# One opening block for four, weights split by parts, and one matmul written as a transpose

**Profile.** One profiled execution on the slowest core, in us unless ns is written; L12 is line 12 of the kernel. 1 busy time (PEld: TensorE's weight loads), 2 busy tenths in 40 slices (PEclk: granted clock), 3 DMA queues, 4 the chain that ended last, 5 costly groups with the idle time before them and its releaser, 6 DMA issues. The chain is left out here.

```text
span 4183.4 us, 114465 instructions
## 1 busy us (share of the span) xinstructions
PE 3860.4 (92%) x44534; PEld 3092.5 (74%) x44534; DVE 2969.0 (71%) x5291; ACT 1910.8 (46%) x4558; POOL 2224.9 (53%) x2594
## 2 busy tenths in 40 slices
PE   4899999999999999999999997999997999799998
PEld 3677777777777777777777775888885554688887
DVE  3688888888888888888888885666554443665565
ACT  1455555555555555555555553323222333333232
POOL 0566666666666666666666664444432221244442
PEclk9899999999999999999999998999998998899999
DMA  1000000000000000000000001322220000232321
GB/s 48 2 12 12 3 12 12 2 12 12 3 12 12 2 12 13 3 12 12 12 3 12 2 3 35 100 92 79 94 62 28 1 1 1 74 101 84 88 78 61
DMA packets 61299, 127.60 MB, mean 31 GB/s; under 512 B 12376, under 2 KB 17368, under 8 KB 58592
## 3 DMA queue, kind: packets, MB, share of 16 engines
q1 hardware_dynamic: 60768, 120.29, 9.2%
HBM read 117.09 MB, written 3.16 MB: 29 GB/s over the span
## 5 line engine op out<-in xcount | busy, mean ns | idle before, releaser
L1529 POOL TENSOR_TENSOR f_il<-f_a,f_ih 128x512 fp32r<-128x512 f32 x264 | 342.6, 1298 | 642.8 <-ACT f_ih L1450 642.8
L835 DVE SCALAR_TENSOR_TENSOR a_bank<-d_raw,d_tabk,a_bank 128x512 f32<-128x512 f32 x768 | 570.5, 743 | 39.1 <-ACT a_bank L738 20.4
L1488 ACT ACTIVATE f_th<-f_bank 128x512 f32<-128x512 f32 x264 | 157.8, 598 | 740.5 <-PE f_bank L228 740.5
L1571 DVE SCALAR_TENSOR_TENSOR f_a<-f_th,f_bank 128x512 f32<-128x512 f32 x264 | 181.6, 688 | 375.2 <-ACT f_th L1488 375.2
L228 PE MATMUL f_bank<-f_xh,f_guh 128*128 128x512 f32 x1024 | 407.6, 398 | 0.0
L228 PE MATMUL f_bank<-f_xl,f_guh 128*128 128x512 f32 x1024 | 404.9, 395 | 0.0
L228 PE MATMUL f_bank<-f_xh,f_gul 128*128 128x512 f32 x1024 | 404.4, 395 | 0.0
L730 ACT ACTIVATE d_raw<-a_bank 128x512 f32<-128x512 f32 x256 | 153.4, 599 | 416.4 <-PE a_bank L228 416.4
L1410 PE MATMUL f_bank<-f_dph,f_il 128*128 128x256 f32 x1024 | 289.5, 283 | 0.0
L1410 PE MATMUL f_bank<-f_dph,f_ih 128*128 128x256 f32 x1024 | 287.8, 281 | 1.7 <-POOL f_il L1529 1.7
L1410 PE MATMUL f_bank<-f_dpl,f_ih 128*128 128x256 f32 x1024 | 289.3, 282 | 0.0
(11 more groups left out here) (306 smaller groups left out, 11497.7 us busy)
## 6 DMA issues: line engine op xcount, KB each, us to landing
f_wb<-f_held SPq DMA_DIRECT2D x512, 128.0 KB, 3.0
f_gur<-in_gu SPq DMA_DIRECT2D x16, 1024.0 KB, 6.2
a_wr<-in_w SPq DMA_DIRECT2D x16, 768.0 KB, 4.3
f_dpr<-in_dp SPq DMA_DIRECT2D x16, 512.0 KB, 7.6
a_wor<-in_wout SPq DMA_DIRECT2D x16, 256.0 KB, 4.6
x<-in_x SPq DMA_DIRECT2D x1, 2048.0 KB, 8.3
f_wb<-f_held SPq DMA_DIRECT2D x8, 256.0 KB, 3.6
out_x<-x SPq DMA_DIRECT2D x1, 2048.0 KB, 7.5
```

Of the source, the lines that this page charges most:

```text
L835: m = nc.vector.scalar_tensor_tensor(y, raw[:, blk, :, j - 1:j - 1 + P], tap(s.par, blk, j - 1), y, ALU.mult, ALU.add)
L1488: nc.scalar.activation(th[:, u.n % 2, :], bank[u.n % 2][:, :], ACT.Tanh, scale=0.5).then_inc(M["th"].handle, 1)
L1529: nc.gpsimd.tensor_tensor(il[:, u.n % IRING, :], a3[:, u.n % 2, :], ih[:, u.n % IRING, :].bitcast(F32), ALU.subtract).then_inc(M["il"].han ...
L1571: nc.vector.scalar_tensor_tensor(a1[:, two, :], th[:, two, :], 1.0, bank[two][:, :], ALU.add, ALU.mult).then_inc(M["a1"].handle, 1)
```

**Timings so far.**

| what | us |
|---|---|
| median of three runs | 4185.49 (4184.86 to 4187.77) |
| the profiled execution, its own time | 4185.21 |
| its span | 4183.4 |
| TensorE (PE) busy, share of the span | 3860.4, 92% |
| VectorE (DVE) busy | 2969.0, 71% |
| GpSimd (POOL) busy | 2224.9, 53% |
| ScalarE (ACT) busy | 1910.8, 46% |

**Reference program.**

```python
x = x + attn_a(layernorm(x))      # delta rule
x = x + ffn(layernorm(x))
x = x + attn_b(layernorm(x))      # causal softmax attention
x = x + ffn(layernorm(x))

def attn_a(h):
    qkvz = h @ W_qkvz             # per key head: q, k, two v, two z
    b, a = split(h @ W_ba)        # 32 + 32 columns
    q, k, v = silu(conv4(q, k, v)); q, k = l2norm(q) / sqrt(128), l2norm(k)
    g = -exp(A_log) * softplus(a + dt_bias); beta = sigmoid(b)
    for t in tokens:              # state is 128 x 128 for each value head
        state = state * exp(g[t])
        delta = (v[t] - k[t] @ state) * beta[t]
        state = state + outer(k[t], delta)
        out[t] = q[t] @ state
    return (rmsnorm(out) * norm_weight * silu(z)) @ W_out
```

**Change tried.** The load of the inputs, the layer norm with its transposes and the factors become one block, `opening`. The input comes in four loads, one for each sequence, and the statistics, the transposes and the projection go sequence by sequence. The projection's operands are exchanged: the weights are held and 512 tokens stream, so that the result has 64 rows of 512 tokens, and four transposes per sequence turn it back. The first head's weights are loaded and split inside the opening, and no longer at the start of `delta_rule`. In the factor chain the reciprocal's steps stand ahead of the wait for the logarithm, on a tile of their own.

```diff
-        norm_transpose(nc, "na_", core, core.x, TILES, xh, xl, bank[0:2])
-        factors(nc, core, xh, xl, tab, bank, wba_in, rows_in, taps_in)
+        opening(nc, core, xh, xl, tab, bank, x_in, cf_in, ch_in, wba_in, rows_in, taps_in, first_loads,
+                first_hi, first_lo, first_wo)
...
+                load_x(0)
+                sp.dma_start(core.cf[:, :, :], cf_in).then_inc(ld_cf, 16)
+                load_x(1)
+                sp.dma_start(wb[:, :, :], wba_in).then_inc(ld_w, 16)
+                sp.dma_start(rows[:, :, :], rows_in).then_inc(ld_w, 16)
+                load_x(2)
+                load_x(3)
+                sp.dma_start(tab[:, :, 6 * FACT:TABW], taps_in).then_inc(ld_taps, 16)
+                sp.dma_start(core.ch[:, :, :], ch_in).then_inc(ld_ch, 16)
+                first_loads(sp)
...
+                def project(b):
+                    tok = slice(b * SEQ, (b + 1) * SEQ)
+                    pe.wait_ge(s_lo, 2 * (b + 1))
+                    if b >= 2:
+                        pe.wait_ge(s_out, b - 1)
+                    three_pass(nc, bank[2 + b % 2][0:2 * NUM_V, :],
+                               [(wbh[:, k, :], wbl[:, k, :], xh[:, k, tok], xl[:, k, tok]) for k in range(KT)]).then_inc(s_mm, 1)
+
+                def back(b):
+                    pe.wait_ge(s_out, b + 1)
+                    for c in range(CHUNKS):
+                        at = c * 2 * NUM_V
+                        m = nc.tensor.transpose(bank[4 + b][:, at:at + 2 * NUM_V], bat[:, b, c * P:(c + 1) * P],
+                                                core.ident[0:2 * NUM_V, 0:2 * NUM_V])
+                    m.then_inc(s_back, 1)
+
+                pe.wait_ge(ld_cf, 16)
+                pe.wait_ge(w_lo, 1)
+                for b in range(BATCH):
+                    turn(2 * b)
+                    turn(2 * b + 1)
+                    if b:
+                        back(b - 1)
+                    project(b)
+                back(BATCH - 1)
                 pe.wait_ge(s_g, 1)
...
+                act.wait_ge(ld_w, 32)
+                nc.scalar.activation(wbh[:, :, :], wb[:, :, :], ACT.Copy).then_inc(w_hi, 1)
                 nc.scalar.activation(ea[:, :], rows[:, 0, :], ACT.Exp).then_inc(s_ea, 1)
+                for b in range(BATCH):
+                    high(2 * b)
+                    high(2 * b + 1)
+                    if b == 2:
+                        first_hi(act, 0)
+                    bring(b)
+                first_hi(act, 1)
...
+                measure(0)
+                dve.wait_ge(w_hi, 1)
                 nc.vector.tensor_tensor(wbl[:, :, :], wb[:, :, :], wbh[:, :, :].bitcast(F32),
-                                        ALU.subtract).then_inc(s_wl, 1)
+                                        ALU.subtract).then_inc(w_lo, 1)
+                measure(1)
+                normalize(0)
+                normalize(1)
+                for b in range(1, BATCH):
+                    if b + 1 < BATCH:
+                        measure(b + 1)
+                    low(2 * b - 2)
+                    normalize(2 * b)
+                    low(2 * b - 1)
+                    normalize(2 * b + 1)
+                    if b >= 2:
+                        spread(b - 2)
+                low(pairs - 2)
+                low(pairs - 1)
+                spread(BATCH - 2)
+                spread(BATCH - 1)
...
                 link(nc.vector.tensor_scalar(w, neg, 1.0, None, ALU.add))
+
+                link(nc.vector.tensor_scalar(less, w, -1.0, None, ALU.add))
+                link(nc.vector.tensor_scalar(y, less, 0.0, None, ALU.is_equal))
+                link(nc.vector.tensor_tensor(less, less, y, ALU.add))
+                link(nc.vector.reciprocal(less, less))
+                link(nc.vector.tensor_tensor(less, less, neg, ALU.mult))
                 dve.wait_ge(s_a, 2)
```

```diff
         def split_hi(act):
-            act.wait_ge(ld, 112)
-            nc.scalar.activation(wqh[:, :, :], wr[:, :, :], ACT.Copy).then_inc(s_hi, 1)
+            act.wait_ge(ld, 16)
+            nc.scalar.activation(cols(wqh, 0, 1), cols(wr, 0, 1), ACT.Copy).then_inc(s_hi, 1)
+            act.wait_ge(ld_v, 96)
             nc.scalar.activation(wvh[:, :, :], vr[:, :, :], ACT.Copy).then_inc(s_hi, 1)
+            nc.scalar.activation(cols(wqh, 1, NGRP), cols(wr, 1, NGRP), ACT.Copy).then_inc(s_hi, 1)
...
         def split_lo(pool):
...
             pool.wait_ge(s_hi, 1)
+            nc.gpsimd.tensor_tensor(cols(wql, 0, 1), cols(wr, 0, 1), cols(wqh, 0, 1).bitcast(F32), ALU.subtract).then_inc(s_lo, 1)
+            pool.wait_ge(ld_v, 96)
             nc.gpsimd.tensor_copy(causal_b[:, :], causal[:, :]).then_inc(s_lo, 1)
-            nc.gpsimd.tensor_tensor(wql[:, :, :], wr[:, :, :], wqh[:, :, :].bitcast(F32), ALU.subtract).then_inc(s_lo, 1)
             pool.wait_ge(s_hi, 2)
             nc.gpsimd.tensor_tensor(wvl[:, :, :], vr[:, :, :], wvh[:, :, :].bitcast(F32), ALU.subtract).then_inc(s_lo, 1)
+            pool.wait_ge(s_hi, 3)
+            nc.gpsimd.tensor_tensor(cols(wql, 1, NGRP), cols(wr, 1, NGRP), cols(wqh, 1, NGRP).bitcast(F32), ALU.subtract).then_inc(s_lo, 1)
...
                 def project_q(n):
...
-                    pe.wait_ge(s_lo, 6)
+                    if n <= 1:
+                        pe.wait_ge(s_lo, 4 if n else 2)
...
                     for t in range(CHUNKS):
-                        m = nc.tensor.matmul(mbank[:, t * P:(t + 1) * P],
-                                             rw[:, n % 2, t, :, :].rearrange("p h s -> p (h s)"), core.ident,
-                                             start=True, stop=True)
+                        m = nc.tensor.transpose(mbank[:, t * P:(t + 1) * P],
+                                                rw[:, n % 2, t, :, :].rearrange("p h s -> p (h s)"), core.ident)
...
+                fill()
                 power(0)
                 power(1)
                 split_lo(pool)
```

More of the change, by code:

```diff
@@ L118, in clear @@
     nc.all_engine_barrier()
[L121 to L139, removed]
@@ L142, in norm_transpose @@
[L142 to L218, removed]
@@ L246, in attn_a, with first_loads, first_hi, first_lo @@
         nwt = top.enter_context(nc.sbuf_tensor("a_nw", [P, 1], F32))
-        norm_transpose(nc, "na_", core, core.x, TILES, xh, xl, bank[0:2])
-        factors(nc, core, xh, xl, tab, bank, wba_in, rows_in, taps_in)
-        delta_rule(nc, core, top, xh, xl, tab, bank, wr, wh, wl, wor, wo, nwt, w_in, nw_in, wout_in)
-def factors(nc, core, xh, xl, tab, bank, wba_in, rows_in, taps_in):
+        w_loaded, wo_loaded, nw_loaded = (core.sem(top, "d_" + n) for n in ("w_loaded", "wo_loaded", "nw_loaded"))
+        early = {n: Mark(core.sem(top, "d_" + n), per) for n, per in dict(w_hi=2, w_lo=2, wo_ready=1, nw_ready=1).items()}
+        def first_loads(sp):
+            sp.dma_start(wr[:, :, :], w_in[0, :, :, :]).then_inc(w_loaded, 16)
+            sp.dma_start(nwt[:, :], nw_in).then_inc(nw_loaded, 16)
+            sp.dma_start(wor[:, :, :], wout_in[0, :, :, :]).then_inc(wo_loaded, 16)
+        part = lambda half: slice(4 * P, WCOLS) if half else slice(0, 4 * P)
+        def first_hi(act, half):
+            act.wait_ge(w_loaded, 16)
+            nc.scalar.activation(wh[:, :, part(half)], wr[:, :, part(half)], ACT.Copy).then_inc(early["w_hi"].handle, 1)
+        def first_lo(pool, half):
+            early["w_hi"].wait(pool, 0, half + 1)
+            nc.gpsimd.tensor_tensor(wl[:, :, part(half)], wr[:, :, part(half)], wh[:, :, part(half)].bitcast(F32), ALU.subtract
+                                    ).then_inc(early["w_lo"].handle, 1)
+        def first_wo(act):
+            act.wait_ge(nw_loaded, 16)
+            nc.scalar.activation(nwt[:, :], nwt[:, :], ACT.Copy, scale=0.5 * float(D) ** 0.5
+                                 ).then_inc(early["nw_ready"].handle, 1)
+            early["nw_ready"].wait(act, 0)
+            act.wait_ge(wo_loaded, 16)
+            nc.scalar.activation(wo[:, 0, :, :], wor[:, :, :], ACT.Copy, scale=nwt[:, 0:1]).then_inc(early["wo_ready"].handle, 1)
+        opening(nc, core, xh, xl, tab, bank, x_in, cf_in, ch_in, wba_in, rows_in, taps_in, first_loads,
+                first_hi, first_lo, first_wo)
+        delta_rule(nc, core, top, xh, xl, tab, bank, wr, wh, wl, wor, wo, nwt, w_in, wout_in,
+                   w_loaded, wo_loaded, nw_loaded, early)
+def opening(nc, core, xh, xl, tab, bank, x_in, cf_in, ch_in, wba_in, rows_in, taps_in, first_loads,
+            first_hi, first_lo, first_wo):
     with ExitStack() as ctx:
@@ L256, in factors @@
         sem = lambda name: core.sem(ctx, "f_" + name)
[L257 removed]
+        x = core.x
+        stats, mv, rstd = sb("stats", [P, TILES, 6]), sb("mv", [P, TILES, 2]), sb("rstd", [P, TILES])
+        xn = sb("xn", [P, 2, 2, HID])
         wb = sb("wb", [P, KT, 2 * NUM_V])
@@ L262, in factors @@
         ea = sb("ea", [P, NUM_V])
+        bat = sb("bat", [2 * NUM_V, BATCH, SEQ])
         ba = sb("ba", [P, 2, NUM_K, CHUNKS, BATCH, RATIO])
```

(127 more changed lines are left out.)

60 lines of the change are left out of this document (24 added, 36 removed).

**Outcome.** Faster: a run takes 1.0% less time than it did.

The kernel after takes 4141.51 us, median of four runs (4139.74 to 4142.0), against 4185.17 us for the kernel before, timed beside it. The ratio is 0.9896 with a 95% interval of 0.9879 to 0.9914. The profiled execution took 4141.74 us and its span is 4140.0 us. One execution of the kernel before, timed beside the first four experiments, fell in a slow state (12361.07 us) and is left out of the comparisons with them.

What follows compares the result with a forecast made beforehand. Where the change acts, serial chains were taken to hold the kernel, with four blocks in sequence and TensorE mostly waiting. Opening 36 + first projection 4 + spreads 7 = 47 us gave 4138 us, between 4125 and 4151.

Steps and rivals of the forecast that it cites:

- 36 us from the opening: Opening: sums spread earlier, no wait for the logarithm, first head's weights ready early; 27 + 1.5 + 7.5 = 36 us.
- 4 us from an earlier first projection of the softmax attention: Softmax attention: first projection waits only for the tokens' low parts, near 3188.5 in place of 3192.26; 4 us.
- 7 us from its spreads: Softmax attention: 16 spreads send 4 matmul instructions, not 8, 0.61 in place of 1.11 us; 8 us, of which 7 counted.
- the serial attention behind it absorbs nothing: Attention behind the opening: a serial chain of heads, so the opening's 36 us reach the end whole.
- The projection's sums ready near 35 us: Opening: sums for the factors spread near 35 us in place of 62.5 us; 27 us less.
- 7 us per quarter of the input: Opening: each quarter takes 7 us from about 7 us on, with VectorE's work and its waits for TensorE.
- 1.5 us from the factor chain: Factor chain: VectorE's wait for the logarithm goes, because the reciprocal runs under it; 1.5 us.
- 7.5 us from the first head's weights being ready: Attention's first matmul, at 89.59: no more wait for its weights to land and be split; 7.5 us.
- The opposite case: First attention: lower TensorE clock, 0.86 for 500 us more, costs about 60 us, 4198 us; chance of slower 0.01.

Runs made afterwards that it cites:

- the first four experiments: The kernel after with: softmax attention of before (4144.11 us); first head's weights late (4147.61 us); projection in old form (4149.93 us); statistics waiting for whole input (4143.38 us).

**Why the prediction was right, and which steps missed.**

The forecast was 4138 us, between 4125 and 4151 us, by 36 us from the opening, 4 us from an earlier first projection of the softmax attention and 7 us from its spreads. Measured were 4141.51 us against 4185.17 us: the opening carried it, and the 4 us didn't come.

**The main cause is the opening.** The delta rule's first matmul moved from 89.59 to 52.82 us, 36.8 of the 43.4 us by which the span shrank. With the new opening alone, and the old softmax attention, the kernel took 4144.11 us against 4183.1 us. The prediction's claim that the serial attention behind it absorbs nothing held to 1.05 us in this pair of traces, less than the scatter of that stage (last section).

**The projection's sums ready near 35 us: right** (34.02 us, 62.48 us before), by an estimated 7 us per quarter of the input. What carries it was seen only in part. The prediction spoke of the early statistics and of the overlap of the quarters. Two runs showed two large parts. With the statistics held until the whole input had landed, the sums were ready 6.2 us later and the delta rule's first matmul came 7.1 us later, though the median of the whole kernel grew by 1.9 us only. With the projection in its old form, tokens held and 64 columns streamed in 96 matmuls, that matmul came 12.75 us later and the median grew by 8.4 us, because TensorE turns the next sequence only behind the projection and VectorE waits for that: 14.7 us of waits in place of 4.8 us. The exchange of the operands was left unpriced in the prediction, and it is the larger of the two. With the old form one sequence follows another after 8.9 us, with the new one after 5.1 to 6.6 us, and the rest of the time goes to the first steps and the last. So the 7 us met the sum without a working behind them, which is in part luck. The rest was not taken apart.

**1.5 us from the factor chain, by VectorE's wait for the logarithm: too much.** The wait went, but the chain from the sums to the last exponential became only 0.63 us shorter. Its first addition reads two tiles from SBUF and took 1.33 us, starting inside a 1.26 us split of the weights on GpSimd; with the weights split later it took 0.69 us, and the chain became 1.32 us shorter. The matmuls near the chain's end took another 0.22 us more than before. The Trainium skill's page "SBUF — State Buffer", section "SBUF: two separate sides", says that VectorE and GpSimd share a port pair, which one of them holds for a whole instruction, also against a VectorE operation with two inputs in SBUF. The two durations agree: the addition ended 0.55 us after the split, somewhat less than the 0.69 us that it takes alone.

**7.5 us from the first head's weights being ready: right.** The gap from the last exponential to the first matmul shrank from 8.30 to 0.62 us, and with the weights loaded and split late again the first matmul came 7.5 us later than in the kernel after.

So the opening's 36.8 us are 28.5, 0.6 and 7.7 us, where 27, 1.5 and 7.5 us were put: that the sum met 36 us is also two misses that cancel.

**4 us from the first projection of the softmax attention: this step failed.** The projection did come 4.7 us sooner. But TensorE's clock then stayed at 0.50 for 23 us, where before it had risen after 3.5 us, and the first subtraction of maxima came 0.7 us later than before, counted from the block's first load. The same 110 matmul records of that stretch kept TensorE busy for 31.55 us in place of 26.13 us, with 7.5 us of idle time in both. With this part of the change alone the kernel took 0.9996 of the time (0.9987 to 1.0006). With matmuls added while TensorE was idle ahead of that projection, the stretch behind it shrank from 39.06 to 33.55 us, the length before the change. The prediction read the gain at the place where a wait ends, and not where the next stage ends. The Trainium skill's page "TensorE: Matmul & The Clock Gate", section "What's actually happening", says that the engine runs at 1.2 or at 2.4 GHz, and that the point of change differs between runs of one kernel. The two levels agree with the rows. A differing point shows here too, among kernels with the same instructions in this place: in five traces with the new splitting and no added matmuls the clock rose 14.6 to 23.1 us behind the first projection. But the stretch took 38.4 to 39.1 us in all five, and 33.6 us in the two with the old splitting, where the clock rose after 3.5 us. Why the same six matmuls bring the clock up in one order and not in the other was not settled.

**7 us from the spreads: the mechanism was right, its size wrong.** A spread fell from 1.11 to 0.61 us, but the next scores wait for a reduction on VectorE that ends 0.63 us after the spread's start. So a spread gives 0.30 us, an estimated 4.8 us for 16. It is the spread's own, and not the splitting's: 11 units took 222.83 to 223.00 us in the three kernels with the spread as a matmul, the one with the new splitting among them, and 219.57 to 219.81 us in the five with it as a transpose. The softmax attention became 5.4 us shorter in all; how its last units made up for the 0.7 us lost at its start was not taken apart.

**The opposite case**, a lower clock for 500 us of the first attention, didn't come: from the delta rule's first matmul to the load of the third head's weights it took 166.81 us before and 165.01 us after, and from there to the load of the last head's weights 1976.3 us in both. (Its price of about 60 us has no working: 500 us at 0.86 in place of 1 would be 70 us or more if TensorE set the pace throughout.)

Of the forecast sum of 47 us the opening gave 36.8 us where 36 us were put, the softmax attention 5.4 us where 11 us were put, and the other blocks together 1.2 us that were not forecast and for which no cause was looked for: 43.4 us from span to span.

**What to carry to other kernels.**

Look for the gain of an earlier start at the end of the stage that follows, not at the wait that it removes: here 4.7 us were won and given back within the first unit, because TensorE's clock rose later. When one engine is made faster inside a slot, ask which other engine ends that slot next, and cap the gain there. In a pipeline of two engines that wait for each other, count both engines' work on the chain: the form of the projection was worth 12.75 us although TensorE had been busy for only 26.0 of the first 58 us.

**What the runs showed that was not expected.**

- The delta rule, 64 steps of the same instructions, took 2481.9 to 2490.4 us over eight traces, and the same softmax attention 391.4 to 395.6 us over four. Nearly all of the delta rule's scatter lies behind the load of the last head's weights: that last part took 340.5 us at a mean granted clock of 0.99 in one trace and 348.9 us at 0.96 in another, while the stretch between the loads for the third and the last head took 1975.9 to 1976.3 us in all eight. A part worth 4 us can't be read from a median of four runs of this kernel; it can be read from marks in the trace.
- Six matmuls of 512 columns at half clock were followed by a rise of the clock in one order of the block's start, and by 12 to 20 us more at half clock in another (to 3202.7 us with the splitting alone, to 3173.8 us in the kernel after).
